# An expert table packed four to a word, in a gated cross-attention and mixture-of-experts block

### What does this kernel compute?

```python
x = x + tanh(g_xattn[0]) * xattn(layernorm(x), ctx_768, ...)   # 128 sequences of 64, 16 heads of 64
x = x + tanh(g_ffn[0])  * ffn(layernorm(x), router_w, w1, b1, w2, b2)

def ffn(h, router_w, w1, b1, w2, b2):
    logits = h @ router_w                          # 14 experts
    e = argmax(logits); weight = softmax(logits)[e]
    hid = gelu(h @ w1[e] + b1[e])                  # exact gelu
    return weight * (hid @ w2[e] + b2[e])
```

### Which lines change?

The expert table is kept with four experts in one integer, 4 bits each. The transpose of the column of experts becomes a product with a 128x32 constant `pack`, whose entry [p, q] is 16^(p - 4q) for the four rows p of group q and else zero; POOL builds it with a memset and four selects. The table shrinks from 128 words to 32, and that of the first 16 tiles from 16 to 4. PE, ACT and DVE read 4 words at the first trip and 5 at each later one, the fifth for the stages that lag behind; the tail is covered by one read instead of two. Each use takes its expert out with a shift and a mask. SP does the same for the first 16 tiles. The row table stays as it was.

```diff
--- before.py
+++ after.py
@@ -152,13 +152,14 @@
         t_expert, t_row, t_base = sb("t_expert", [P, 1]), sb("t_row", [P, 1]), sb("t_base", [P, 1])
         t_cols = sb("t_cols", [P, 2])
         row_tab = sb("row_tab", [1, P], I32)
+        pack = sb("pack", [P, P // PACK])
 
         ends_1, full, cum_1, move_1 = sb("ends_1", [P, E], I32), sb("full", [P, E]), sb("cum_1", [P, E]), sb("move_1", [P, E])
         cum_r = sb("cum_r", [P, E])
         past_1, past_move_1, taken = sb("past_1", [P, E]), sb("past_move_1", [P, E]), sb("taken", [P, E])
         expert_1, row_1, cols_1 = sb("expert_1", [P, 1]), sb("row_1", [P, 1]), sb("cols_1", [P, 2])
-        row_tab_1, expert_tab_1 = sb("row_tab_1", [1, UNITS], I32), sb("expert_tab_1", [1, UNITS], I32)
-        expert_tab = sb("expert_tab", [1, P], I32)
+        row_tab_1, expert_tab_1 = sb("row_tab_1", [1, UNITS], I32), sb("expert_tab_1", [1, UNITS // PACK], I32)
+        expert_tab = sb("expert_tab", [1, P // PACK], I32)
         b1_rows = sb("b1_rows", [E * FK, P])
         b1_sb = sb("b1_sb", [P, SLOTS * FK])
         b2_sb = sb("b2_sb", [P, SLOTS * D])
@@ -231,7 +232,7 @@
 
         s_cols, s_tabT, s_tab = sem("s_cols"), sem("s_tabT"), sem("s_tab")
         s_row_tab = sem("s_row_tab")
-        s_link1, s_cols1, s_tab1T, s_tab1 = sem("s_link1"), sem("s_cols1"), sem("s_tab1T"), sem("s_tab1")
+        s_pack, s_link1, s_cols1, s_tab1T, s_tab1 = sem("s_pack"), sem("s_link1"), sem("s_cols1"), sem("s_tab1T"), sem("s_tab1")
         s_soft = sem("s_soft")
         f_wl = [sem(f"f_wl{i}") for i in range(4)]
         s_rootx = sem("s_rootx")
@@ -305,29 +306,32 @@
                 skip_runtime_bounds_check_because="the table's entries are clamped where they are worked out")
             return values
 
-        def ffn_run(eng, engine, ffn, behind, ahead):
-
-
-            def experts(values, i):
-                return lambda n: values[behind + i - n]
-
+        def ffn_run(eng, engine, ffn):
+
+
+            def experts(words, i):
+                def expert(n):
+                    at = PACK + i - n
+                    return eng.snap((words[at // PACK] >> (4 * (at % PACK))) & (SLOTS - 1))
+                return expert
+
+            words = [None] + list(entries(engine, expert_tab, 0, RING // PACK, 2 ** 16 - 1))
             for i in range(RING):
-                if i == 0:
-                    values = [None] * behind + list(entries(engine, expert_tab, 0, RING - ahead, SLOTS - 1))
-                ffn(UNITS + i, 1, i, [i - n >= 0 for n in range(5)], experts(values, i))
+                ffn(UNITS + i, 1, i, [i - n >= 0 for n in range(5)], experts(words, i))
             with eng.Fori(2, TRIPS) as v:
-                values = list(entries(engine, expert_tab, (v - 1) * RING - behind, RING - ahead + behind, SLOTS - 1))
+                words = entries(engine, expert_tab, (v - 1) * (RING // PACK) - 1, RING // PACK + 1, 2 ** 16 - 1)
                 for i in range(RING):
-                    ffn(v * RING + i, v, i, [True] * 5, experts(values, i))
+                    ffn(v * RING + i, v, i, [True] * 5, experts(words, i))
+            words = entries(engine, expert_tab, (TRIPS - 1) * (RING // PACK) - 1, RING // PACK + 1, 2 ** 16 - 1)
             for t in range(TRIPS * RING, TILES + 4):
-                if t % RING == 0:
-                    count = min(RING - ahead, TILES - t) + behind
-                    values = list(entries(engine, expert_tab, t - UNITS - behind, max(count, 1), SLOTS - 1))
-                ffn(t, t // RING, t % RING, [t - n < TILES for n in range(5)], experts(values, t % RING))
+                ffn(t, t // RING, t % RING, [t - n < TILES for n in range(5)], experts(words, t - TRIPS * RING))
 
         def unit_words(engine):
 
-            return list(entries(engine, expert_tab_1, 0, UNITS, SLOTS - 1))
+            return list(entries(engine, expert_tab_1, 0, UNITS // PACK, 2 ** 16 - 1))
+
+        def unit_expert(eng, words, j):
+            return eng.snap((words[j // PACK] >> (4 * (j % PACK))) & (SLOTS - 1))
 
         block = stack.enter_context(nc.Block(no_gpsimd_drain=True))
 
@@ -389,7 +393,7 @@
 
             def unit_w1(j):
 
-                e = words[j]
+                e = unit_expert(sp, words, j)
                 if j >= 4:
                     sp.wait_ge(f_w1, j - 3)
                 sp.dma_start(w1_tile[j % 4], w1_sb[:, bass.ds(sp.snap(e * F), F)]).then_inc(f_wl[j % 4], 16)
@@ -601,6 +605,14 @@
             roots(Plan(-1, 2))
             run(pool, step)
 
+            def pack_rows():
+
+                pool.memset(pack[:, :], 0.0).then_inc(s_pack, 1)
+                for n in range(PACK):
+                    pool.wait_ge(s_pack, n + 1)
+                    pool.affine_select(out=pack[:, :], in_=pack[:, :], compare_op=ALU.not_equal, fill=float(SLOTS ** n), base=-n,
+                                       pattern=[[-PACK, P // PACK]], channel_multiplier=1).then_inc(s_pack, 1)
+
             def send_out(t, i):
 
                 pool.wait_ge(f_out, t + 1)
@@ -609,6 +621,7 @@
                                         tile_out[i], None, bounds_check=TOK - 1, oob_is_err=False).then_inc(f_scat[i], 16)
 
             send(E61)
+            pack_rows()
             normalise(E61)
             normalise(E62)
             roots(E62)
@@ -846,7 +859,7 @@
 
             def unit_gelu(j):
 
-                e = words[j]
+                e = unit_expert(act, words, j)
                 at = [act.snap(e * FK + k) for k in range(FK)]
                 if j == 0:
                     act.wait_ge(s_b1, 1)
@@ -931,7 +944,7 @@
             unit_gelu(14)
             unit_gelu(15)
             act.wait_ge(s_tab, 1)
-            ffn_run(act, mybir.EngineType.Activation, ffn, 2, 2)
+            ffn_run(act, mybir.EngineType.Activation, ffn)
 
 
         @block.tensor
@@ -1237,9 +1250,10 @@
             misc[1], misc[2], misc[3] = (s_sub, PAIRS - 1), (s_sub, PAIRS - 1), (s_sub63, 2)
             def table_T(cols, ready, count, done):
 
+                pe.wait_ge(s_pack, PACK + 1)
                 pe.wait_ge(ready, count)
                 pe.transpose(psM[0:1, 0:P], cols[:, 0:1], ident[:, :])
-                pe.transpose(psM[0:1, P:2 * P], cols[:, 1:2], ident[:, :]).then_inc(done, 1)
+                pe.matmul(psM[0:1, P:P + P // PACK], cols[:, 1:2], pack[:, :], start=True, stop=True).then_inc(done, 1)
 
             def b1_T():
 
@@ -1271,7 +1285,7 @@
 
             def unit_W2(j):
 
-                e = words[j]
+                e = unit_expert(pe, words, j)
                 at = [pe.snap(e * F + k * D) for k in range(FK)]
                 o = 512 * (j % 2)
                 if j < 2:
@@ -1383,7 +1397,7 @@
             unit_W2(14)
             unit_W2(15)
             pe.wait_ge(s_tab, 1)
-            ffn_run(pe, mybir.EngineType.PE, ffn, 4, 4)
+            ffn_run(pe, mybir.EngineType.PE, ffn)
 
 
         @block.vector
@@ -1657,7 +1671,7 @@
 
                 dve.wait_ge(s_tab1T, 1)
                 dve.tensor_copy(row_tab_1[:, :], psM[0:1, 0:UNITS]).then_inc(s_tab1, 1)
-                dve.tensor_copy(expert_tab_1[:, :], psM[0:1, P:P + UNITS]).then_inc(s_tab1, 1)
+                dve.tensor_copy(expert_tab_1[:, :], psM[0:1, P:P + UNITS // PACK]).then_inc(s_tab1, 1)
 
             def taken_1():
 
@@ -1775,11 +1789,11 @@
 
                 dve.wait_ge(s_tabT, 1)
                 dve.tensor_copy(row_tab[:, :], psM[0:1, 0:P]).then_inc(s_row_tab, 1)
-                dve.tensor_copy(expert_tab[:, :], psM[0:1, P:2 * P]).then_inc(s_tab, 1)
+                dve.tensor_copy(expert_tab[:, :], psM[0:1, P:P + P // PACK]).then_inc(s_tab, 1)
 
             def unit_out(j):
 
-                e = words[j]
+                e = unit_expert(dve, words, j)
                 b2_at = dve.snap(e * D)
                 o = 512 * (j % 2)
                 if j == 0:
@@ -1878,7 +1892,7 @@
                                              tile_rows[r][:, 0:D], ALU.mult, ALU.add).then_inc(f_out, 1)
 
             dve.wait_ge(s_tab, 1)
-            ffn_run(dve, mybir.EngineType.DVE, ffn, 4, 0)
+            ffn_run(dve, mybir.EngineType.DVE, ffn)
 
 
 _INS = ['x', 'ctx_768', 'g_xattn', 'g_ffn', 'L0_xattn_g_x', 'L0_xattn_b_x', 'L0_xattn_g_c', 'L0_xattn_b_c',
```

### What does the profiler show before the change?

The page is one execution under the profiler, slowest core; times in us unless marked ns, Lnnn a source line. Parts: engine busy times, 40 slices in busy tenths (PEclk is TensorE's granted clock), DMA queues, the critical chain, the costliest instruction groups (busy, mean ns, idle before and its releaser), DMA issues.

```text
span 818.3 us, 33789 instructions
## 1 busy us (share of the span) xinstructions
PE 757.3 (93%) x12696; PEld 685.7 (84%) x12697; DVE 568.6 (69%) x1518; ACT 564.8 (69%) x1172; POOL 476.7 (58%) x1033
## 2 busy tenths in 40 slices
PE   5899999999999999999999999999999996767774
PEld 5688998999999898999999899999989885766764
DVE  4357777777777777777777777777777766454544
ACT  3677777777777777777777777777777664444442
POOL 3455566666666666666666666666666545455556
PEclk8999999999999999999999999999999999899979
DMA  4750011011011101111001111101000063444330
GB/s 124 225 147 20 21 34 33 31 31 31 31 31 31 37 31 33 35 31 31 31 31 34 35 33 31 34 29 35 21 22 22 23 179 101 140 118 113 102 97 24
DMA packets 52306, 45.80 MB, mean 56 GB/s; under 512 B 14726, under 2 KB 47783, under 8 KB 52250
## 3 DMA queue, kind: packets, MB, share of 16 engines
q1 hardware_dynamic: 45770, 32.23, 14.3%
q0 software_dynamic: 5536, 12.80, 4.5%
q10 hardware_dynamic: 944, 0.01, 0.1%
HBM read 28.15 MB, written 15.48 MB: 53 GB/s over the span
## 4 chain that ended last, share of the span: by engine, by line
PE 87%; issue 4%; ACT 3%; ACTq 1%; POOL 1%; another core or an unknown queue 1%; DMA 1%; DVE 1%; DVEq 0%; POOLq 0%
PE psJ L947 12%; PE psJ L948 11%; PE psJ L949 11%; PE psS L1006 9%; PE psO L1046 8%; PE psT L1071 8%; PE psM L1080 3%; PE psM L1081 3%; PE psM L1088 3%; PE psO L1232 3%; PE psM L1223 2%; PE psT L1223 2%; PE psM L958 1%; PE psM L1111 1%; PE psT L1268 1%
## 5 line engine op out<-in xcount | busy, mean ns | idle before, releaser
L517 POOL TENSOR_TENSOR probs<-probs,row_inv 128x1024 f32<-128x1024 f32 x63 | 119.8, 1901 | 22.4 <-DVE row_inv L1473 14.3
L671 ACT ACTIVATE QT<-psJ 128x512 f32<-128x512 f32 x128 | 76.4, 598 | 52.1 <-PE psJ L949 45.5
L1481 DVE TENSOR_TENSOR OT_l<-psO,OT_h 128x1024 fp32r<-128x1024 f32 x60 | 73.5, 1225 | 50.1 <-ACT OT_h L710 50.1
L671 ACT ACTIVATE KT<-psJ 128x512 f32<-128x512 f32 x128 | 77.5, 605 | 40.5 <-PE psJ L949 40.0
L1468 DVE TENSOR_REDUCE row_sum<-probs 128x16 f32<-128x1024 f32 x63 | 76.8, 1219 | 38.7 <-ACT probs L723 38.6
L717 ACT ACTIVATE PTs<-psT 128x512 f32<-128x512 f32 x126 | 75.9, 602 | 29.6 <-PE psT L1071 29.5
L1432 DVE TENSOR_REDUCE row_max<-psS 128x16 f32<-128x1024 f32 x63 | 76.2, 1210 | 18.7 <-PE psS L1006 18.7
L1006 PE MATMUL psS<-KT,QT 64*64 64x64 f32 x4032 | 82.5, 223 | 2.7 <-ACT KT L671 0.8
L1006 PEld LDWEIGHTS psS<-KT,QT 64*64 64x64 f32 x4032 | 70.1, 135 | 15.9 <-issue 11.2
L1071 PE MATMUL psT<-ident,probs 128*128 128x128 f32 x504 | 80.1, 281 | 1.0 <-ACT PTs L717 0.8
L723 ACT ACTIVATE probs<-probs 128x1024 f32<-128x1024 f32 x63 | 66.4, 1054 | 20.6 <-DVE probs L1439 20.6
(11 more groups left out here) (295 smaller groups left out, 2150.3 us busy)
## 6 DMA issues: line engine op xcount, KB each, us to landing
V<-rows_by_expert SPq DMA_DIRECT2D x42, 129.0 KB
QT<-rows_by_expert SPq DMA_DIRECT2D x35, 129.0 KB
x_in<-in_x_dram SPq DMA_DIRECT2D x32, 128.0 KB, 2.2
x_res<-in_x_dram SPq DMA_DIRECT2D x32, 128.0 KB, 2.1
c_in<-in_ctx_dram SPq DMA_DIRECT2D x32, 96.0 KB, 2.3
KT<-w_sb SPq DMA_DIRECT2D x16, 128.0 KB
rows_by_expert<-pad_row SPq DMA_DIRECT2D x1, 1806.0 KB, 12.5
w_sb<-in_L_ffn_w_dram SPq DMA_DIRECT2D x1, 1792.0 KB, 8.5
```

The source lines that it names most:

```text
L517: pool.tensor_tensor(pr, pr, row_inv[:, p.k % 2, :].unsqueeze(2).to_broadcast([P, 16, SEQ]), ALU.mult).then_inc(s_norm, 1)
L671: act.activation(dst, psJ[n % 2][:, :], ACT.Copy).then_inc(s_jobev, 1)
```

### How fast was the old version?

| | |
|---|---|
| time, median of 3 | 820.47 us |
| the profiled execution | 820.47 us, span 818.3 us |
| PE busy | 757.3 us (93%) |
| DVE busy | 568.6 us (69%) |
| ACT busy | 564.8 us (69%) |
| POOL busy | 476.7 us (58%) |
| chain that ended last | PE 87%, issue 4%, ACT 3%, ACTq 1% |
| 690 to 819 us: PE, DVE, ACT, POOL busy | 90.2, 62.5, 54.7, 71.7 us |

### Faster or slower?

| | before | changed |
|---|---|---|
| time, median | 823.62 us (14 runs) | 827.96 us (14 runs) |
| range | 818.19 to 826.07 us | 825.89 to 830.10 us |
| the profiled execution | 820.47 us, span 818.3 us | 832.44 us, span 830.7 us |
| last stage: from the copy of the row table (697.1, 699.2 us) to the last scatter's issue | 118.4 us | 128.6 us |

The account below looks back on a forecast made before the run. It took stalls in the last stage's expert tiles, notably ACT's table reads, as the bound: 7.7 us saved less 4.0 us (2.5 load waits, 1 decoding, 0.5 pack constant) is 3.7 us, giving 816.5 us, range 811 to 821.

Parts of the forecast that it names:

- 7.7 less 2.5 taken back: Chain of waits: shorter reads save 7.2 us in the last stage and 0.5 us elsewhere; later load waits take back 2.5 us.
- 2.2 us at each of four trips: Start of each 16-tile trip, last stage: ACT reads 4 or 5 words instead of 16, saving 2.2 us.
- ACT's reads are the dear ones: Trip starts, last stage: ACT's table read stalls 3.0 to 3.6 us, 0.20 us a word; DVE reads as much in 1.36 us.
- Decoding adds a shift and a mask ...; mostly hidden, 1 us: Each expert use: shift and mask take 0.02 to 0.05 us, mostly hidden, costing 1 us in all.
- The rival named for the other side: Last stage: decoding costs 6 us over 61 tiles, read savings are lost, POOL adds 2 us; 828.5 us, no separate chance.
- the ring: Row loads' 16 buffers, freed by output scatters: load queue waited 20 us in 12 waits; in the rival it keeps read savings.
- The other stalls are row loads that have not landed: Last stage: remaining stalls, one of 3.59 us, wait for row loads; such waits grow, so 2.5 us is taken back.
- The pack constant's 0.5 us: Five small POOL operations building the constant ahead of a normalise were to cost 0.5 us.

### Why was the prediction wrong?

The prediction said 816.5 us, 3.7 us less than the 820.47 us known then (which would be 816.8 us), in a range of 811 to 821 us, and gave 70 in 100 to a change of less than 1% either way, 23 to faster and 7 to slower than that. The kernel took 827.96 us, 0.6% more than the 823.62 us of the kernel before. The main cause is the shift and mask with which PE, ACT and DVE take an expert out of its word: with the same short reads and no decode the kernel took 824.85 us, 0.44% less than before (0.9956, interval 0.9927 to 0.9984), while with the decode, as changed, it takes 0.61% more (1.0061, interval 1.0039 to 1.0084). That puts the decode at about 1%, 8 to 9 us (0.7 to 1.4%, as the two kernels ran on different chips). With the long reads kept, the same decode cost only 0.36% (1.0005 to 1.0067); that it costs more beside short reads is measured, and the reason is open.

- **The reads get shorter and that pays: right in direction, too high in size.** With no decode the short reads gave 3.6 us, against a forecast of 5.2 us (7.7 less 2.5 taken back). ACT's median read fell from 3.26 to 1.13 us. But the forecast took 2.2 us at each of four trips, and at the first trip ACT's read was only 1.28 us long and fell by 0.96 us.
- **"ACT's reads are the dear ones", 0.20 us a word: the figure holds, but not as a price of ACT.** The same engine took 1.23 us for 16 words of the table of the first 16 tiles and 1.28 us for 14 words at the first trip. What goes with the price is the word at which a read starts. The reads that took ACT 3.57, 3.59 and 3.26 us (16, 16 and 15 words, 0.22 us a word) start at words 14, 30 and 46, because ACT reads two words back; PE and DVE read four back and start at multiples of four. The changed kernel's five words start at words 3, 7 and 11 and take all three engines 1.12 to 1.36 us. So PE and DVE gained next to nothing. No run moved the start alone. An unpacked table that ACT reads from four words back may save most of what the packing was for, without any decode; this was not tried. The Trainium skill ("Runtime: NRT & Kernel Launch", section "Instruction fetch mechanics") has about 200 ns per register for loads into registers; the 0.22 us a word agree, and ACT's 1.23 us for 16 words don't.
- **"Decoding adds a shift and a mask ...; mostly hidden, 1 us": this is the step that failed.** The recorded length of an operation, 0.04 us, was taken for its cost, and its place for the one in the source. The 1 us stands against 8 to 9 us by the two kernels above. The compiler places the operations behind the tile's wait. On ACT the way from the first operation behind the wait to the gelu went from 0.100 to 0.229 us at the 32 tiles where ACT stood idle (32 x 0.129 = 4.1 us), on PE that to W2 from 0.095 to 0.289 us at 12 tiles (12 x 0.194 = 2.3 us). W1, gelu and W2 of a tile follow each other, so both lie in one chain. ACT's idle time ahead of gelu and copy together grew from 57.3 to 64.8 us (65.0 us in a second profile); without the decode it is 62.3 us. These delays on ACT and PE come to 6.4 us if each counts in full, so the place explains a part of the cost and not all of it, as the runs below also say.
- **The rival named for the other side was near the mechanism.** It charged ACT's decode 6 us, let the ring keep what the reads save, added 2 us for the POOL operations, and ended at 828.5 us. The reads did pay, and the decode beside them cost more than 6 us. That 828.5 us lies so close to the measured 827.96 us is luck: it is 8.0 us above the 820.47 us that it started from, and the change cost 5 us.
- **"The other stalls are row loads that have not landed", 2.5 us taken back: wrong.** In the 3.59 us stall at 776.17 us of the kernel before, the next tile's rows had been loaded 14 us earlier (landed 766.3, copied 780.4 us). In both kernels row loads land about 2 us after their issue and 4 us or more, in the median 12.5 and 14.0 us, ahead of ACT's copy. What the profile calls "another core or an unknown queue" there is PE's results arriving late (last section).
- **The pack constant's 0.5 us** can't be told from scatter: its five POOL operations take 0.14 and 4 x 0.21 us, and from the last normalisation to the row table's copy the profiles have 39.5 us before and 40.0 and 40.2 us after, but 38.0 to 41.4 us in other kernels without it.

How the cost divides between the place and the number of the operations is only partly settled. Six operations a tile, added to the kernel before on ACT alone, cost 0.56% behind the wait (1.0022 to 1.0089) and 0.30% ahead of it (1.0003 to 1.0056), and on PE ahead of its waits nothing (0.9969 to 1.0032). With PE reading an undecoded table the changed kernel is as fast as before (0.9999, interval 0.9972 to 1.0025), which points to PE's decode, between the gelu and W2, as a large part. With PE and DVE both undecoded it took 0.27% more than before (0.9996 to 1.0057), which doesn't bear that out, and overlaps it. Yet with the decode moved ahead of the waits on all three engines, the kernel still takes 0.40% more than before (interval 1.0013 to 1.0067), and of the change's 0.6% only 0.2% is recovered, within the scatter. So that the decode costs is shown; how it costs is shown only for the delays behind the waits, and the rest stays open. Not tried: decoding once per trip, and each engine's decode taken away alone in one group of runs on one chip.

### What carries over to other kernels?

Register arithmetic is not free because it isn't counted as busy: look where the compiler puts it. In a chain in which one engine waits for the next for each tile, an operation behind the wait comes on top at every tile at which the engine stood idle (0.129 us on ACT here), while a long read at the top of a trip is paid once for 16 tiles. Not all such delay reaches the end: 7.9 us in the trace were 4.6 us in the time. Before a read is shortened, compare it with other reads of the same engine: ACT's 16 words took 1.23 us where the read started at word 0 and 3.57 us where it started at word 14. Fewer words to read is a gain only if the decode per use is less than the reads saved, and both are measurable in one run each: one with short reads and no decode, one with decode and long reads. The whole is still measured by itself: here the parts, 0.44% gained and 0.36% lost, didn't add up to its 0.61%.

### What did the runs show of the hardware?

- Register operations are recorded with 0.032 to 0.045 us, but follow each other at 0.064 us on ACT, 0.074 to 0.08 us on DVE and 0.097 us on PE: two of them are 0.13, 0.15 to 0.16 and 0.19 us of delay.
- What a read from SBUF into registers takes goes with the word at which it starts, not with the engine. Starting at a multiple of four: 4 words 0.32 to 0.35 us (ACT, PE, DVE at the first trip of the changed kernel), 16 words 1.23 us on ACT (table of the first 16 tiles) and 1.12 us on PE, 20 words 1.36 us on DVE. Starting elsewhere: 5 words 1.12 to 1.36 us on all three, 16 words 3.57 us on ACT. This is read from the starts in the source; no run changed a start alone.
- PE's results can arrive about 3 us after the matmul should have ended. In the changed kernel, start us, us, engine, line, operation, then idle time before it:

```profile
718.31 0.61 PE L1236 MATMUL psM<-zx,KT 128*128 128x128 f32 x4
...
719.32 0.61 PE L1236 MATMUL psT<-zx,KT 128*128 128x128 f32 x4
...
720.21 0.27 PE L1229 MATMUL psJ<-ident,V 128*128 128x128 f32 x1
...
721.96 0.62 ACT L851 ACTIVATE KT<-psM,b_sb 128x128 f32<-128x128 f32 x2 [2.98 <-remote]
...
723.44 0.29 DVE L1889 TENSOR_TENSOR ysum<-psO,b_sb 128x128 f32<-128x128 f32 x1 [3.97 <-remote]
```

W1 into psM should have ended at 718.9 us, and the next update of its semaphore came at 721.71 us. The following results of W2, W1 and the transpose, modelled between 719.4 and 720.5 us, were all announced between 723.24 and 723.42 us. Every kernel of this study has such stalls. In the two profiles of the changed kernel many of them lie 7.6 or some 15 us apart. What causes them was not found; it is not the loading of instructions, at least in the stall of 4.03 us at 772.56 us, as the instruction queues moved nothing from 766 to 802 us; PE was at its higher clock, 2.4 GHz, in the stall shown here, and the rows that it needed had landed.
